# GpSimd's log differences of a head group: one instruction of 2048 columns in place of four of 512

## The chip, the cores and the metric

One core of one Trainium2 chip runs the whole program. The metric is the device time of one execution in microseconds (us), the median of several runs; lower is better.

## The reference, cut to what matters

A decoder layer: self-attention with an angle kernel, cross-attention to a context, and a routed feed-forward part. GpSimd works only in the first of them and in the scatters of the last. What it computes is the middle of this:

```python
q = _l2norm(to_heads(q)); k = _l2norm(to_heads(k))            # 8 batches, 16 heads of 8
cos = jnp.einsum('bhsd,bhtd->bhst', q, k)                     # 256 x 256 for each head
g_dist = jnp.arccos(jnp.clip(cos, -1.0 + EPS, 1.0 - EPS))
attn_score = (1.0 + g_dist) ** (-3.2)
n_c = jnp.sum(attn_score, axis=-2)                            # and n_r
k_tilde = n_r ** -1 * attn_score * n_c ** -1
probs = k_tilde / jnp.maximum(jnp.sum(k_tilde, axis=-1, keepdims=True), 1e-12)
out = jnp.einsum('bhst,bhtd->bhsd', probs, v)
```

The kernel takes the arccosine from ln(1 + c) and ln(1 - c): ScalarE takes both logarithms, GpSimd their difference, ScalarE then Tanh, Arctan, Ln and Exp of it.

## The kernel before

The 8 batches run through a software pipeline of steps; each engine has a fixed list of pieces for a step, and the pieces of one step belong to different batches. The 16 heads of a batch are four groups of four heads, 128 partitions x 2048 columns in `X` and in `L`. For a group, TensorE makes the cosines, VectorE clips them into `X` (L677), ScalarE writes one logarithm to `L` and the other over `X` (L442, L443), GpSimd puts their difference in `L` (L352), and ScalarE goes on once `diff_done` of that group has been raised (L455). ScalarE's four differences of a batch are served in the order 0, 1, 3, 2. VectorE meanwhile has its own list: the sums of squares of the heads of a later batch (L631 to L636), maxima of the cross-attention's scores (L794), statistics of the residual (L603 to L608), and the sums `ncol` of the kernel values (L705).

Of the kernel before, what the change touches and what calls it, by code (L numbers as in the profile page):

```python
# [21 lines left out]
ALU = mybir.AluOpType  # L22
# [91 lines left out]
def build(nc, x, ctx_in, wqkv, bqkv, wout, bout, gam, wq, wk, wks, wv, wo, wr, w1, b1, w2, b2, cst, sel, out):  # L114
    ctx = ExitStack()
    with ctx:
        def sb(name, shape, dt=F32):
            return ctx.enter_context(nc.sbuf_tensor(name, shape, dt))
# [4 lines left out]
        def sem(name):  # L123
            return ctx.enter_context(nc.semaphore(name))
# [52 lines left out]
        X = sb("X", [P, NH, 2, S])  # L177
        L = sb("L", [P, NH, 2, S])
# [76 lines left out]
        ln_done, diff_done, chain, kern_done, vp_ready = ([sem(f"{name}{g}") for g in range(4)] for name in  # L255
                                                          ("ln_done", "diff_done", "chain", "kern_done", "vp_ready"))
# [88 lines left out]
        @block.gpsimd  # L345
        def _(pool):
            @per_batch
            def differences(n, g):
                pool.wait_ge(ln_done[g], n + 1)
                hs = slice(4 * g, 4 * g + 4)  # L350
                for h in range(4 * g, 4 * g + 4):
                    last = pool.tensor_tensor(L[:, h, :, :], X[:, h, :, :], L[:, h, :, :], ALU.subtract)  # L352
                last.then_inc(diff_done[g], 1)


            def step(t):
                differences(t, 0)
                differences(t, 1)
                differences(t, 3)
                differences(t, 2)  # L360

            for t in range(FIRST, LAST):
                step(t)

            pool.wait_ge(dest_ready, 1)
            pool.wait_ge(zeroed, 16)
            for t in range(NT):
                pool.indirect_dma_start(x_slots, bass.IndirectOffsetOnAxis(ap=dest[:, t:t + 1], axis=0),  # L368
                                        tok[:, t, :], None, bounds_check=SLOTS - 1, oob_is_err=False)\
                    .then_inc(scattered, 16)  # L370

            pool.wait_ge(out_done, 64)
            for e in range(1, NE):
                pool.wait_ge(y_stored, e)
                for c, rows in enumerate((P, P, CAP - 2 * P)):
                    pool.indirect_dma_start(out, bass.IndirectOffsetOnAxis(ap=ids[0:rows, e - 1, c:c + 1], axis=0),
                                            yo[0:rows, e % 2, c, :], None, bounds_check=NB * S - 1, oob_is_err=False)\
                        .then_inc(y_saved[e % 2], 16)
# [1049 lines left out]
```

## Time and profile before

| | before |
|---|---|
| time, median of 3 runs | 708.19 us (706.66 to 708.2) |
| time of the profiled execution | 709.23 us |
| its span | 707.4 us |
| TensorE (matmul) busy | 561.7 us, 79% |
| VectorE busy | 526.3 us, 74% |
| ScalarE busy | 493.7 us, 70% |
| GpSimd busy | 202.5 us, 29% |
| GpSimd's differences, L352 | 128 instructions, 166.6 us, 1337 ns each |
| share of TensorE, ScalarE and VectorE in the chain that ended last | 32%, 30%, 23% |

The span is that of the profiled execution from its first to its last instruction. The shares are averages over stages: in the eight pipeline steps with differences, of about 60 us each, ScalarE and VectorE are both busy nine tenths of the time and more, and the last 200 us are the routed part, in which no difference is taken.

### The profile page before, as it was taken

To read this page: it belongs to the slowest core of one execution; us is meant where nothing else is said; L and a number is where in the kernel's file an instruction comes from. 1 tells how busy PE (TensorE), PEld (TensorE's weight loads), DVE (VectorE), ACT (ScalarE), POOL (GpSimd) and SP (SyncE) were. 2 spreads that over 40 slices of the span, in tenths; PEclk is the share of its full clock that TensorE was granted. 3 is DMA by queue.
4 is the path that set the end of the run, shared out by engine and by line. 5 is a ranking of instruction groups with operands and counts; after the bars stand their busy time and mean duration, and the time that the engine had idled before them with its cause. 6 is when DMAs were issued, how large, how long until landed. Compare 5 with 4: busy or idle time off the path is not lost.

```text
span 707.4 us, 11961 instructions
## 1 busy us (share of the span) xinstructions
PE 561.7 (79%) x4646; PEld 329.3 (47%) x4646; DVE 526.3 (74%) x1128; ACT 493.7 (70%) x410; POOL 202.5 (29%) x169
## 2 busy tenths in 40 slices
PE   2425587699799889979979988997898857896994
PEld 0103143355255455544635544554454435664674
DVE  6796878978998998899898889767665238922441
ACT  1099778999999999999999999999811411112110
POOL 0074056008205603800740550280000000035144
PEclk9855557999999999999999999999998986968898
DMA  8600000000000000000000000000026000003500
GB/s 258 131 0 1 0 1 0 1 1 2 0 2 1 1 1 2 1 1 1 2 0 2 1 1 1 1 2 0 2 68 201 1 1 1 2 32 100 166 18 26
DMA packets 15529, 18.34 MB, mean 26 GB/s; under 512 B 1779, under 2 KB 11305, under 8 KB 15474
## 3 DMA queue, kind: packets, MB, share of 16 engines
q1 hardware_dynamic: 14034, 14.93, 7.4%
q0 software_dynamic: 1440, 2.65, 1.1%
q8 instruction: 38, 0.62, 0.4%
q14 instruction: 17, 0.14, 0.1%
HBM read 11.58 MB, written 6.60 MB: 26 GB/s over the span
## 4 chain that ended last, share of the span: by engine, by line
PE 32%; ACT 30%; DVE 23%; issue 5%; DVEq 4%; POOL 2%; PEld 1%; DMA 1%; SPq 0%; ACTq 0%; POOLq 0%; PEldq 0%
ACT L L455 5%; ACT L L461 5%; ACT L L471 5%; ACT L L477 4%; PE psS L1180 4%; ACT E L403 3%; PE psO L1191 3%; DVE X L677 3%; DVE ncol L705 3%; PE psW L1206 3%; DVE negm L794 2%; ACT X L443 2%; PE psW L1128 2%; PE psW L1046 2%; DVEq L692 2%
## 5 line engine op out<-in xcount | busy, mean ns | idle before, releaser
L352 POOL TENSOR_TENSOR L<-X,L 128x512 f32<-128x512 f32 x128 | 166.6, 1337 | 311.3 <-ACT X L443 311.3
L403 ACT ACTIVATE E<-psS 128x1024 f32<-128x1024 f32 x64 | 65.1, 1016 | 30.7 <-PE psS L1180 30.5
L794 DVE TENSOR_REDUCE negm<-psW 128x1 bf16<-128x512 f32 x128 | 81.6, 682 | 6.1 <-PE psW L1151 6.1
L677 DVE TENSOR_SCALAR X<-psC 128x1024 f32<-128x1024 f32 x64 | 77.8, 1216 | 9.1 <-PE psC L1067 7.1
L705 DVE TENSOR_REDUCE ncol<-L 128x8 f32<-128x2048 f32 x32 | 72.9, 2279 | 7.5 <-ACT L L477 7.4
L1180 PE MATMUL psS<-qf,kf 64*128 64x256 f32 x512 | 69.6, 392 | 0.0
L442 ACT ACTIVATE L<-X 128x2048 f32<-128x2048 f32 x32 | 60.8, 1900 | 5.6 <-PE psW L1078 5.4
L471 ACT ACTIVATE L<-L,cols 128x2048 f32<-128x2048 f32 x32 | 63.9, 1995 | 0.1
L1191 PE MATMUL psO<-E,V 128*32 128x256 f32 x1024 | 61.7, 381 | 0.0
L477 ACT ACTIVATE L<-L 128x2048 f32<-128x2048 f32 x32 | 61.0, 1908 | 0.6
L443 ACT ACTIVATE X<-X 128x2048 f32<-128x2048 f32 x32 | 60.6, 1895 | 0.0
L455 ACT ACTIVATE L<-L 128x2048 f32<-128x2048 f32 x32 | 59.6, 1902 | 1.3 <-POOL L L352 1.2
L368 POOL DMA_INDIRECT x_slots<-tok,E x16 | 15.7, 981 | 155.3 <-DVE E L969 150.7
L461 ACT ACTIVATE L<-L 128x2048 f32<-128x2048 f32 x32 | 59.1, 1895 | 0.0
L1180 PEld LDWEIGHTS psS<-qf,kf 64*128 64x128 f32 x512 | 52.7, 197 | 4.6
L1151 PE MATMUL psW<-kf,qf 64*128 64x512 bf16 x128 | 35.5, 400 | 18.4 <-DVE negm L794 11.2
L1067 PE MATMUL psC<-qT,kT 32*128 32x256 f16 x256 | 28.1, 300 | 19.0 <-DVE X L677 18.7
L1078 PE MATMUL psW<-L,vp 128*10 128x256 f32 x512 | 36.9, 413 | 7.2 <-DVE vp L699 7.0
L1191 PEld LDWEIGHTS psO<-E,V 128*32 128x32 f32 x1024 | 30.9, 110 | 25.2 <-issue 7.3
L1173 PE MATMUL psS<-mT,sel_s 64*128 64x512 bf16 x128 | 25.9, 397 | 14.4 <-ACT E L403 12.5
L1091 PE MATMUL psW<-cT,wk_s 128*128 128x256 f32 x64 | 24.1, 461 | 12.3 <-DVE cT L726 7.1
L1151 PEld LDWEIGHTS psW<-kf,qf 64*128 64x128 bf16 x128 | 9.3, 93 | 48.9 <-DVE negm L794 20.6
(197 smaller groups left out, 1010.6 us busy)
## 6 DMA issues: line engine op xcount, KB each, us to landing
x_slots<-aoT SPq DMA_DIRECT2D x1, 2248.8 KB, 13.7
X<-in_w SPq DMA_DIRECT2D x1, 2048.0 KB, 9.8
L<-x_slots SPq DMA_DIRECT2D x7, 257.0 KB, 3.3
out_x<-L SPq DMA_DIRECT2D x4, 256.0 KB, 3.8
tok<-in_x SPq DMA_DIRECT2D x1, 896.0 KB, 6.1
kcs<-in_b SPq DMA_DIRECT2D x1, 512.0 KB, 3.3
L<-x_slots SPq DMA_DIRECT2D x7, 64.2 KB, 3.6
cst_s<-in_cst SPq DMA_DIRECT2D x1, 396.0 KB
```

The costliest lines, as they stand in the source:

```text
L352: last = pool.tensor_tensor(L[:, h, :, :], X[:, h, :, :], L[:, h, :, :], ALU.subtract)
L403: act.activation(E[:, u, :, :, :].rearrange("p h c q -> p h (c q)"), psS[:, :, :], ACT.Exp, scale=XD ** -0.5).then_inc(exps_done, 1)
L443: act.activation(X[:, hs, :, :], X[:, hs, :, :], ACT.Ln, bias=1.0, scale=-1.0).then_inc(ln_done[g], 1)
L455: act.activation(xg, xg, ACT.Tanh, scale=0.25).then_inc(chain[g], 1)
L461: act.activation(xg, xg, ACT.Arctan).then_inc(chain[g], 1)
L471: act.activation(xg, xg, ACT.Ln, bias=cols[:, 0:1], scale=2.0).then_inc(chain[g], 1)
L477: act.activation(xg, xg, ACT.Exp, scale=DECAY).then_inc(kern_done[g], 1)
L677: dve.tensor_scalar(X[:, 4 * g + 2 * pair:4 * g + 2 * pair + 2, :, :].rearrange("p a b c -> p (a b c)"), psC[:, :, :].rearrange("p a b -> ...
L705: dve.tensor_reduce(out=ncol[:, hs, :], in_=L[:, hs, :, :], op=ALU.add, axis=AX)
L794: dve.tensor_reduce(out=negm[:, k // 2 % 2, at:at + 1], in_=w, op=ALU.max, axis=AX, negate=True).then_inc(read, 1)
L1180: mm = pe.matmul(psS[:, h, c * S:(c + 1) * S], kf[rows, pair, at:at + P], qf[rows, pair, :], start=False, stop=True, skip_group_check=True)
L1191: mm = pe.matmul(psO[32 * j:32 * j + 32, part, :], V[:, 2 * half + c, 4 * g + j, 32 * part:32 * part + 32], E[:, 4 * g + 2 * half + j // 2 ...
```

## The change

GpSimd subtracts a group's four heads in one `tensor_tensor` over 128 x 2048, where it issued four over 128 x 512. Operands, order of the groups, waits and the signal per group are the same; the signal hangs on the one instruction.

```diff
             def differences(n, g):
                 pool.wait_ge(ln_done[g], n + 1)
                 hs = slice(4 * g, 4 * g + 4)
-                for h in range(4 * g, 4 * g + 4):
-                    last = pool.tensor_tensor(L[:, h, :, :], X[:, h, :, :], L[:, h, :, :], ALU.subtract)
-                last.then_inc(diff_done[g], 1)
+                pool.tensor_tensor(L[:, hs, :, :], X[:, hs, :, :], L[:, hs, :, :], ALU.subtract).then_inc(diff_done[g], 1)
```

## Rows read from the trace of the kernel before

**Rows 1.** Timeline of one step: start us, length us, engine, line, operation.
```profile
336.40 9.91 POOL L352 TENSOR_TENSOR L<-X,L 128x512 f32<-128x512 f32 x8 [35.38 <-ACT X L443]
...
349.66 11.25 POOL L352 TENSOR_TENSOR L<-X,L 128x512 f32<-128x512 f32 x8 [3.35 <-ACT X L443]
...
355.01 1.03 DVE L631 TENSOR_TENSOR qn<-qk 128x512 f32<-128x512 f32 x1
...
356.89 0.37 DVE L636 TENSOR_SCALAR ss<-ss 128x64 f32<-128x64 f32 x1
```

**Rows 2.** Three lines of VectorE over the span: duration ns min/median/max.
```profile
L631 DVE TENSOR_TENSOR qn<-qk x8: 691/1020/1524, 11.9 to 355.0; 128x512 f32<-128x512 f32 x8
...
L636 DVE TENSOR_SCALAR ss<-ss x8: 195/358/372, 13.4 to 356.9; 128x64 f32<-128x64 f32 x8
...
L608 DVE TENSOR_SCALAR var<-mv x16: 169/170/1090, 104.3 to 576.4; 128x2 f32<-128x2 f32 x16
```

**Rows 3.** Timeline of VectorE later in the same step.
```profile
388.77 2.29 DVE L705 TENSOR_REDUCE ncol<-L 128x8 f32<-128x2048 f32 x1 [1.13 <-ACT L L477]
```

## The prediction

> In the steps where the change acts, ScalarE and VectorE are both nearly full; GpSimd is not the bound. Eight differences take 9.91 us undisturbed, 1.24 us each [rows 1], and ScalarE hardly waits for them, so whatever the single instruction saves in fixed cost lies off the path.
>
> What the change moves is how long GpSimd keeps VectorE out. Some VectorE instructions stretch while a difference runs: L631 from 0.69 to 1.02 and 1.52 us, L636 from 0.20 to 0.36, L608 from 0.17 to 1.09 at worst [rows 2]. In the step shown, L631 begins at 355.01 and takes 1.03, so it waited until 355.35 and ran until 356.04; L636 ends at 357.26, which is 1.22 us, one difference, after that [rows 1]. I read this as exclusion for the length of one instruction, with a turn for the other engine at its end. The pair of groups lasts 11.25 us instead of 9.91 for the same reason [rows 1].
>
> With one instruction of about 4 x 1.24 = 5.0 us, L631 still waits for group 3 to end, group 2 then takes the port at about 356.0, and L636 would wait from 356.89 to about 361.0: some 3.9 us more on VectorE. If L631 comes late, it pays the same wait instead. L608, which hands ScalarE its variance, may lose 0.5 to 1 us too. VectorE's slack behind this is the 1.13 us wait of L705 [rows 3] and little else, so I expect 2.5 to 3.5 us a step to reach the end. Six steps have a sum of squares beside differences: 6 x 3 = 18 us, and about 2 us for L608 and the first step. 708 + 20 = 728 us.
>
> The strongest way to the other side: the port is shared inside a long instruction, VectorE loses nothing new, and the shorter differences spare ScalarE its 1 to 2 us of waiting, which gives 706 us.
>
> I predict 728 us, 8 times in 10 between 712 and 744. Chances: faster by over 0.3% 0.06, within 0.3% 0.10, slower by over 0.3% 0.84.

## The result and the profile after

The kernel with one instruction of 2048 columns a group is slower.

| | before | after |
|---|---|---|
| time, median of 4 runs each | 708.20 us (706.66 to 708.83) | 732.30 us (730.38 to 735.07) |
| ratio | | 1.0347, 95% interval 1.0305 to 1.0388 |
| profiled execution, span | 707.4 us | 728.6 us |
| VectorE busy | 526.3 us | 548.9 us |
| ScalarE busy | 493.7 us | 494.4 us |
| GpSimd busy | 202.5 us | 186.2 us |

GpSimd itself got faster, and VectorE, whose instructions nobody touched, is busy 22.6 us more, about as much as the span grew (21.2 us). Busy time of an instruction holds the time in which it has started and can't go on. The change makes the file two lines shorter, so L629 of the kernel after is L631 of the kernel before, and so on by two.

From the page of the kernel after, its list of the costliest groups, the line of GpSimd's differences, whose idle time is waiting for the logarithms:

```profile
L351 POOL TENSOR_TENSOR L<-X,L 128x2048 f32<-128x2048 f32 x32 | 150.4, 4719 | 348.0 <-ACT X L441 348.0
```

Single lines of the kernel after, as the views by line give them: duration in ns as min/median/max, then first and last start.

```profile
L351 POOL TENSOR_TENSOR L<-X,L x32: 4522/4558/5393, 38.8 to 494.3; 128x2048 f32<-128x2048 f32 x32
...
L629 DVE TENSOR_TENSOR qn<-qk x8: 691/894/5114, 12.1 to 369.7; 128x512 f32<-128x512 f32 x8
...
L631 DVE TENSOR_REDUCE ss<-qn x8: 685/686/687, 12.9 to 374.9; 128x64 f32<-128x512 f32 x8
...
L634 DVE TENSOR_SCALAR ss<-ss x8: 195/195/3634, 13.6 to 375.7; 128x64 f32<-128x64 f32 x8
...
L606 DVE TENSOR_SCALAR var<-mv x16: 169/171/3691, 103.1 to 597.2; 128x2 f32<-128x2 f32 x16
```

The maxima of the same three lines stood at 1.52, 0.37 and 1.09 us before [rows 2]. In what follows, the square is `qn<-qk` (L631 before, L629 after), the maximum is the one with 1e-24, `ss<-ss` (L636 and L634), and the variance is `var<-mv` (L608 and L606). Their shortest lengths, 0.691, 0.195 and 0.169 us, are the same in both kernels; the first three squares and maxima, which met no difference of GpSimd, have them. The reduction between them, L631, has 0.685 to 0.687 us wherever it runs, beside GpSimd too.

The timeline of VectorE and GpSimd in one step (start us, length us, engine, line, operation), kernel after:

```profile
369.75 4.55 POOL L351 TENSOR_TENSOR L<-X,L 128x2048 f32<-128x2048 f32 x1
```

```profile
368.95 0.69 DVE L780 COPY qf<-psW 128x512 f32<-128x512 f32 x1
369.74 5.11 DVE L629 TENSOR_TENSOR qn<-qk 128x512 f32<-128x512 f32 x1
374.93 0.69 DVE L631 TENSOR_REDUCE ss<-qn 128x64 f32<-128x512 f32 x1
375.69 0.20 DVE L634 TENSOR_SCALAR ss<-ss 128x64 f32<-128x64 f32 x1
```

The second difference of the pair fills 369.75 to 374.30. The square is over at 374.85; with its 0.69 us it got going at 374.16, so the end of GpSimd's instruction let it go. In the step before that one, the square comes in just ahead of GpSimd's second instruction, which is stretched by 0.55 us in its turn, and the maximum meets it:

```profile
306.31 5.10 POOL L351 TENSOR_TENSOR L<-X,L 128x2048 f32<-128x2048 f32 x1
```

```profile
306.30 0.69 DVE L629 TENSOR_TENSOR qn<-qk 128x512 f32<-128x512 f32 x1
307.07 0.69 DVE L631 TENSOR_REDUCE ss<-qn 128x64 f32<-128x512 f32 x1
307.83 3.63 DVE L634 TENSOR_SCALAR ss<-ss 128x64 f32<-128x64 f32 x1
```

GpSimd's instruction ends at 311.41 and the maximum at 311.46. The Trainium skill, "SBUF — State Buffer", section "SBUF: two separate sides", calls the port pair of VectorE and GpSimd "an exclusive lock, not a bandwidth split", taken for the whole instruction by whichever starts first, against VectorE's instructions with two SBUF inputs or in a mode with two ports; the two excerpts agree with the length, 4.4 and 3.4 us of waiting under an instruction of 4.5 us. Who starts first they don't settle: in both, the square's record begins 0.01 us ahead of GpSimd's, and it was held in one and ran in the other.

Steps, counted from one start of the first pair of differences to the next (from the timelines of GpSimd), with VectorE's two or three held instructions in the kernel after:

| step after begins at | length before | length after | more | square, maximum, variance after |
|---|---|---|---|---|
| 94.17 | 64.95 | 65.55 | 0.60 | 4.00, 0.20, 0.24 |
| 159.72 | 59.05 | 63.18 | 4.13 | 1.10, 3.63, 1.72 |
| 222.90 | 59.90 | 64.78 | 4.88 | 5.11, 0.20, 0.69 |
| 287.68 | 59.89 | 63.44 | 3.55 | 0.69, 3.63, 0.69 |
| 351.12 | 59.88 | 64.31 | 4.43 | 5.11, 0.20, 0.69 |
| 415.43 | 59.06 | 61.07 | 2.01 | none, none, 1.91 |

From the last start on both kernels take 252.1 us. In the step at 94.17 the two executions differ in more than the hold: ScalarE waits 5.5 us for the matmuls ahead of its copy (1.9 us before), but in the kernel before it waited 4.7 us for its variance there (2.1 us after), and TensorE's granted clock was 0.50 over the first 16 us of the step, where it was 0.91 and then 0.50 after the change. So the 0.60 us is a net of a loss and of time that the kernel before lost otherwise.

The 2.01 us of the step at 415.43 go with TensorE's clock, not with the variance held for 1.91 us, for which ScalarE waits 0.2 us. What ScalarE waits for is further on (ScalarE's timeline and two windows, kernel after):

```profile
460.59 1.02 ACT L401 ACTIVATE E<-psS 128x1024 f32<-128x1024 f32 x1 [1.66 <-PE psS L1178]
```

```profile
451.43:455.43 4.00, 3.28 (x20) 2.40 (x16) 4.00 (x6) 3.97 (x3) 0.00 (x0) 0.60 0.01 4
455.43:459.43 4.00, 4.00 (x20) 3.61 (x20) 3.83 (x7) 3.50 (x3) 0.00 (x0) 0.54 0.00 0
```

The granted clock, the third number from the end, is 0.60 and 0.54; in the kernel before it was 1.00 in the same part of the step. Why it fell there, more than 75 us behind the last hold of the square, stays open.

How the wait reaches the end is in the chain that ended last, kernel after, in order of time (start us, length us, what):

```profile
369.74 5.11 DVE qn L629
...
375.88 0.61 DVE negm L792
376.50 0.04 issue
376.54 0.40 PE psW L1149
376.94 3.47 PE psS L1132 x4
380.40 0.02 issue
380.43 1.02 ACT V L423
```

VectorE's maxima of the cross-attention's scores (`negm`, L792) come late, TensorE waits for them before it can go on in its list to the value projection (L1132), and ScalarE waits for that. The timelines of TensorE and ScalarE, kernel after:

```profile
376.54 0.40 PE L1149 MATMUL psW<-kf,qf 64*128 64x512 bf16 x1 [4.25 <-DVE negm L792]
376.87 3.52 PE L1132 MATMUL psS<-wv_s,lT 128*128 128x512 f32 x4
```

```profile
372.42 3.69 ACT L459 ACTIVATE L<-L 128x2048 f32<-128x2048 f32 x2
380.43 1.02 ACT L423 ACTIVATE V<-psS 128x1024 f32<-128x1024 f32 x1 [4.31 <-PE psS L1132]
```

In the kernel before the same four matmuls begin at 358.24 and take 1.98 us, and ScalarE, busy until 361.39 with what stands ahead of its copy, doesn't wait:

```profile
358.24 1.98 PE L1134 MATMUL psS<-wv_s,lT 128*128 128x512 f32 x4
```

```profile
357.70 3.69 ACT L461 ACTIVATE L<-L 128x2048 f32<-128x2048 f32 x2
361.30 1.00 ACT L425 ACTIVATE V<-psS 128x1024 f32<-128x1024 f32 x1
```

In the kernel before the granted clock was 1.00 over these matmuls (358.2 to 360.3); in the kernel after they take 3.52 us, at a lower clock. Windows of the kernel after (window: length, busy us and count by engine, granted clock, DMA share, GB/s):

```profile
372.30:376.50 4.20, 0.00 (x0) 0.00 (x0) 4.05 (x5) 3.81 (x3) 2.00 (x1) 1.00 0.00 0
376.50:380.40 3.90, 3.86 (x7) 1.15 (x7) 3.50 (x5) 0.00 (x0) 0.00 (x0) 0.59 0.01 2
380.40:384.40 4.00, 3.86 (x16) 1.38 (x16) 3.54 (x7) 3.97 (x3) 0.00 (x0) 0.98 0.00 0
```

TensorE did nothing for 4.2 us at a granted clock of 1.00 (2.4 GHz), then worked at 0.59, which is mostly the lower level of 1.2 GHz, and was back afterwards. The four matmuls of this line took 3.78, 3.78, 3.56 and 3.52 us in the four steps from 159.72 on. The Trainium skill, "TensorE: Matmul & The Clock Gate", Part 1, has the engine fall to 1.2 GHz after it has been idle; the windows agree.

### The profile page after: what moved, and what is told of

It reads as the page before. It is cut to its first block, busy times and chain, and to the rows that moved or that the text cites. A ratio compares the mean times of both kernels' runs of the same rounds, so it can differ in the third digit from the quotient of the medians.

```text
span 728.6 us, 11865 instructions
## 1 busy us (share of the span) xinstructions
PE 564.0 (77%) x4646; PEld 327.4 (45%) x4646; DVE 548.9 (75%) x1128; ACT 494.4 (68%) x410; POOL 186.2 (26%) x73
## 4 chain that ended last, share of the span: by engine, by line
PE 36%; ACT 27%; DVE 22%; issue 6%; DVEq 3%; POOL 3%; PEld 1%; DMA 1%; SPq 0%; POOLq 0%; ACTq 0%; PEldq 0%
ACT L L469 6%; ACT L L475 5%; ACT L L459 4%; PE psS L1178 4%; ACT E L401 4%; PE psO L1189 4%; PE psW L1126 3%; ACT L L453 3%; DVE X L675 3%; PE psW L1204 3%; PE psS L1132 3%; DVE qn L629 2%; ACT V L423 2%; DVE stack L663 2%; DVE negm L792 2%
## 5 line engine op out<-in xcount | busy, mean ns | idle before, releaser
L351 POOL TENSOR_TENSOR L<-X,L 128x2048 f32<-128x2048 f32 x32 | 150.4, 4719 | 348.0 <-ACT X L441 348.0
L792 DVE TENSOR_REDUCE negm<-psW 128x1 bf16<-128x512 f32 x128 | 81.8, 685 | 9.7 <-PE psW L1149 9.7
L459 ACT ACTIVATE L<-L 128x2048 f32<-128x2048 f32 x32 | 59.1, 1896 | 0.0
L423 ACT ACTIVATE V<-psS 128x1024 f32<-128x1024 f32 x16 | 16.2, 1014 | 32.3 <-PE psS L1132 29.9
```

The lines of the kernel that those rows point to most:

```text
L351: pool.tensor_tensor(L[:, hs, :, :], X[:, hs, :, :], L[:, hs, :, :], ALU.subtract).then_inc(diff_done[g], 1)
L459: act.activation(xg, xg, ACT.Arctan).then_inc(chain[g], 1)
L792: dve.tensor_reduce(out=negm[:, k // 2 % 2, at:at + 1], in_=w, op=ALU.max, axis=AX, negate=True).then_inc(read, 1)
```

## The experiments

The theory: some of VectorE's instructions are shut out for the whole length of a GpSimd instruction, and this held time, which grows with that length, is the loss. The rival: the long instruction costs in another way, by its later signal or by slowing all work beside it. A second question is whether a hold of 3 to 4 us in VectorE's list can cost as much as was measured.

### Sums of squares moved away, with 2048 columns and with 512

The edit in both kernels (the first batch's piece stays, since a later load of statistics hangs on it):

```diff
                 queries(t - 1, 0)
-                square_sums(t + 2)
+                if t + 2 == 0:
+                    square_sums(t + 2)
                 maxima(t - 1, 0)
...
                 context_turned(t)
+                if t + 2 > 0:
+                    square_sums(t + 2)
                 maxima(t - 1, 3)
```

With 2048 columns a group:

> The changed kernel (one instruction of 2048 columns a group) with VectorE's sums of squares moved some ten pieces down its list, to where GpSimd is idle; the first batch's stay where they were. Theory, exclusion: VectorE was shut out for the length of a GpSimd instruction, and its two waits in five steps (5.11, 3.63 us and the like) made nearly all of the loss. They are gone here: the square runs in 0.69 us and the maximum in 0.20 us in every step, and the kernel takes 708 to 714 us; what is left of the loss is the wait of the variance of the residual and of the first step. Rival, the long instruction costs by itself (a later signal to ScalarE, a slower port for all of VectorE's work beside it): the order of two short pieces is no matter, and the time stays at 728 us or more.

With 512, the control:

> The control: the same move of the sums of squares with the four instructions of 512 columns. Exclusion: the waits that are spared are 0.3 to 0.8 and 0.17 us a step, so 705 to 709 us, within 1% of the kernel before, and the kernel with 2048 columns and the same order lies less than 7 us above it, where the two lay 24 us apart in the old order. Rival, the move itself makes the kernel faster (the maxima come earlier on VectorE): this kernel gains 10 us or more over the kernel before, and then the recovery with 2048 columns says nothing on exclusion.

Measured: 722.80 us (721.86 to 724.70) with 2048 columns, ratio to the kernel before 1.0182 (1.0127 to 1.0237); 723.12 us (722.34 to 723.60) with 512, ratio 1.0181 (1.0130 to 1.0233); the kernel before, in the same call, 710.25 us. Both expected times were missed, for a reason that neither theory named: the move itself costs 13 us, even with the short instructions, where the rival had it save time. The timeline of VectorE in the kernel with 512 columns shows part of why, two waits for TensorE that the kernel before hasn't there:

```profile
374.42 0.54 DVE L726 TENSOR_SCALAR cT<-psW,gam_s 128x256 f32<-128x256 f32 x1 [2.24 <-PE psW L1037]
375.06 0.69 DVE L631 TENSOR_TENSOR qn<-qk 128x512 f32<-128x512 f32 x1
...
380.81 0.69 DVE L731 TENSOR_TENSOR kcs<-psW,cst_s 128x512 f32<-128x512 f32 x1 [1.03 <-PE psW L1095]
```

What follows: the two kernels, 24.1 us apart in the old order, are 0.3 us apart in this one, where square and maximum run in 0.69 and 0.20 us in both. In sum the length of the GpSimd instruction costs nothing here, where no square stands beside it. The equality is a net: with 2048 columns the first step is 3.3 us longer (54.55 and 51.22 us), and two of the later ones are 1.6 and 1.5 us shorter. And the order changed the balance of the engines as well, so this pair alone doesn't say that the old order with 2048 columns would come back to 708 us without its holds. That needed a run with the old order kept, the next but one.

### Two instructions of 1024 columns

```diff
-                pool.tensor_tensor(L[:, hs, :, :], X[:, hs, :, :], L[:, hs, :, :], ALU.subtract).then_inc(diff_done[g], 1)
+                for h in (4 * g, 4 * g + 2):
+                    last = pool.tensor_tensor(L[:, h:h + 2, :, :], X[:, h:h + 2, :, :], L[:, h:h + 2, :, :], ALU.subtract)
+                last.then_inc(diff_done[g], 1)
```

> Two instructions of 1024 columns a group, all else as in the changed kernel. Exclusion for the length of one instruction: an instruction of 1024 columns takes about 2.4 us, so no VectorE instruction is stretched by more than about 2.4 us, and where the maximum follows a square that waited it waits about 2.4 - 0.85 = 1.5 us; a step loses about a third of what 2048 columns cost, and the kernel takes 711 to 718 us. Rival, exclusion per head group (the port is held until the queue of GpSimd runs dry, or the signal makes the difference): the waits reach 4 to 5 us and the time is 725 us or more. Rival, rate sharing: the stretches don't grow with the length of GpSimd's instruction.

Measured: 714.04 us (712.13 to 722.30, 10 runs), ratio to the kernel before 1.0063 (1.0019 to 1.0107). The single lines, as above (line numbers as before the change):

```profile
L352 POOL TENSOR_TENSOR L<-X,L x64: 2337/2372/3096, 38.9 to 478.7; 128x1024 f32<-128x1024 f32 x64
...
L636 DVE TENSOR_SCALAR ss<-ss x8: 195/1440/1457, 13.7 to 359.5; 128x64 f32<-128x64 f32 x8
...
L608 DVE TENSOR_SCALAR var<-mv x16: 168/170/2041, 101.9 to 579.1; 128x2 f32<-128x2 f32 x16
```

```profile
357.89 0.73 DVE L631 TENSOR_TENSOR qn<-qk 128x512 f32<-128x512 f32 x1
358.69 0.69 DVE L633 TENSOR_REDUCE ss<-qn 128x64 f32<-128x512 f32 x1
359.46 1.45 DVE L636 TENSOR_SCALAR ss<-ss 128x64 f32<-128x64 f32 x1
```

```profile
358.03 2.83 POOL L352 TENSOR_TENSOR L<-X,L 128x1024 f32<-128x1024 f32 x1
```

GpSimd's instruction that begins at 358.03 waits for the square and ends at 360.86; the maximum ends at 360.91. So the maximum takes 0.37, 1.45 and 3.63 us with 512, 1024 and 2048 columns: each time what is left of GpSimd's instruction after the reduction. That fits exclusion for one instruction. It doesn't fit sharing by rate, in which the stretch would not grow with the length, nor exclusion for the whole group, in which it would have reached 4 us and more.

### The same place in VectorE's list, with instructions of another kind

```diff
-                dve.tensor_tensor(sq, qk[:, :, :], qk[:, :, :], ALU.mult)
+                dve.tensor_reduce(out=part[:, 0:64], in_=qk[:, :, :].rearrange("p c (g d) -> p (c g) d", d=DH), op=ALU.add, axis=AX)
                 dve.drain()
+                one = ones32[:, 0:DH].rearrange("p (a d) -> p a d", a=1)
                 dve.tensor_reduce(out=ss[:, :, :, :].rearrange("p c k h -> p (c k h)"),
-                                  in_=sq.rearrange("p c (g d) -> p (c g) d", d=DH), op=ALU.add, axis=AX)
+                                  in_=one.to_broadcast([P, 4 * NH, DH]), op=ALU.add, axis=AX)
                 dve.drain()
-                dve.tensor_scalar(ss[:, :, :, :], ss[:, :, :, :], 1e-24, None, ALU.max).then_inc(ss_ready, 1)
+                dve.tensor_reduce(out=part[:, 64:72], in_=one.to_broadcast([P, 8, DH]), op=ALU.add, axis=AX).then_inc(ss_ready, 1)
```

> The changed kernel, VectorE's order kept, but the three instructions of the sums of squares replaced by reductions with one source and nearly the same lengths. Left out: the squares and the floor of 1e-24; the heads are scaled by the constant 8 ** -0.5 instead of by their own lengths. In the changed kernel's trace the reduction between the square and the maximum ran in 0.69 us beside GpSimd, as it does alone. Exclusion of some kinds of VectorE instruction for the length of one of GpSimd: no stretch is left at this place, and the time comes back to 708 to 714 us, the rest above 708 being the stretched variances of the residual. Rival, the long GpSimd instruction costs wherever VectorE works beside it: replacing the kind of three short instructions does nothing, 728 us or more.

Measured: 710.44 us (705.29 to 714.61, 10 runs) beside 710.24 us of the kernel before in the same call, ratio 1.0001 (0.9967 to 1.0036). The loss is gone, with GpSimd's instruction of 2048 columns and VectorE's order untouched. (With 10 and 13 runs the interval is 0.35% to either side, so some 2.5 us could be left or gained.) VectorE at this place:

```profile
350.46 0.69 DVE L630 TENSOR_REDUCE part<-qk 128x64 f32<-128x512 f32 x1
351.22 0.69 DVE L633 TENSOR_REDUCE ss<-ones 128x64 f32<-128x512 f32 x1
351.98 0.22 DVE L636 TENSOR_REDUCE part<-ones 128x8 f32<-128x64 f32 x1
```

All three run at their length alone, while GpSimd works from 345.12 to 355.03, and the step from 331.85 to 391.74 lasts 59.89 us, as before. The four full steps, which took 59.05, 59.90, 59.89 and 59.88 us in the kernel before and 63.18, 64.78, 63.44 and 64.31 us in the changed kernel, take 59.28, 59.88, 59.88 and 59.89 us here. The variance, which was not edited, is still held, up to 3.68 us, and costs next to nothing: the step after them, with a variance of 1.91 us as in the changed kernel, takes 59.30 us (59.06 before, 61.07 in the changed kernel). The step ahead of them takes 59.02 us where the kernel before took 64.95; the granted clock over its first 8 us is 0.91 here and 0.50 there, so that step compares badly between single executions.

### A delay of the same size put into the kernel before

```diff
             def square_sums(n):
+                if n >= 3:
+                    for c, rep in ((0, 4), (1, 2)):
+                        dve.tensor_reduce(out=idle[:, c, 0:rep], in_=wk_s[:, :].rearrange("p (a d) -> p a d", a=1).to_broadcast([P, rep, INNER]),
+                                          op=ALU.add, axis=AX)
                 dve.drain()
```

> The kernel before, four instructions of 512 columns a group, with 3.4 us of VectorE work that reads only constants (reductions of 2048 and 1024 columns) put ahead of the square, in the five steps in which the changed kernel's trace has VectorE held there (2.8 to 3.9 us a step more than before). Theory: the held time of VectorE passes nearly whole to the end, since its list is full up to the maxima that TensorE and then ScalarE wait for; so a plain delay of that size does the same, 5 x 3.4 = 17 us, 722 to 728 us. Rival, VectorE's slack takes up most of such a delay and the loss of the changed kernel comes from something else: 708 to 716 us.

Measured: 730.69 us (729.35 to 731.47), ratio 1.0278 (1.0228 to 1.0327), 20.5 us above the 710.24 us of the kernel before; a little above the expected range. The reductions took 2.28 and 1.21 us, some 3.4 us a step together, 17 us in five steps. The last four of those steps are 3.9, 5.5, 4.8 and 4.7 us longer than before, and ScalarE waits at the same place:

```profile
382.47 1.02 ACT L426 ACTIVATE V<-psS 128x1024 f32<-128x1024 f32 x1 [4.56 <-PE psS L1139]
```

```profile
378.40:382.40 4.00, 4.00 (x7) 1.21 (x6) 3.18 (x5) 0.00 (x0) 0.00 (x0) 0.50 0.00 0
```

The window is that of the four matmuls: the granted clock is 0.50, 1.2 GHz, after TensorE had waited. So a bare delay of VectorE at this place, with the short GpSimd instructions, makes a loss of this size, with the slower matmuls in it, by itself.

## Why the prediction was right

The measured 732.3 us (708.2 before) lie within the forecast of 728 us (712 to 744). The mechanism was right; the sum came as close as it did partly by luck, since the count of steps was too high and a term that was left out, TensorE's clock, made up for it.

**GpSimd is not the bound, and what it saves is worth nothing.** Right. A group's differences went from 4.96 us to 4.52 us, and ScalarE's waits for them, 1.2 us in the whole kernel before, vanished; the kernel still became 24 us slower. The Trainium skill, "GPSIMD Engine Reference", section 3.1, has 4497 ns for a `tensor_tensor` of 2048 float32 columns (an addition); the shortest subtraction here took 4522 ns.

**The main cause: some of VectorE's instructions wait for the end of GpSimd's instruction, so a four times longer instruction holds them about four times as long, and the held time reaches the end of the kernel.** The forecast read this from stretched instructions beside the short differences; it is right, and shown from both sides. The instructions are those of the sums of squares of the heads: the square (a `tensor_tensor` with both inputs in SBUF, 0.69 us long) and, after a reduction that is never held, the maximum with 1e-24 (a `tensor_scalar` in place, 0.20 us). In five steps one of them was held, and they took up to 5.11 and 3.63 us. With them replaced by single-source reductions of about the same length at the same place, 2048 columns cost nothing (ratio to before 1.0001, 0.9967 to 1.0036), and the four full steps of the pipeline took 59.3 to 59.9 us, as before the change (59.1 to 59.9), not 63.2 to 64.8. With two instructions of 1024 columns a group the maximum took 1.45 us and the kernel 714.0 us. And 3.4 us of other work put into VectorE's list there in five steps, with the short differences kept, gave 730.7 us.

**The size of one hold.** The forecast had 3.9 us more at the maximum, from a GpSimd instruction of 4 x 1.24 = 5.0 us; with 4.52 us it was 3.26 us more where the maximum paid (0.37 to 3.63 us). It had also said that the square pays instead if it comes late, and in three steps of five it did, with a hold of up to 4.42 us: GpSimd's second instruction had begun 1.1 us before it once, and within 0.01 us of it twice.

**Number of steps.** The forecast counted six steps at 3 us. There were five with a sum of squares beside differences, and the first of them, with 4.00 us for the square, was only 0.6 us longer than in the kernel before. What hid the hold there isn't settled: in the traced execution of the kernel before, TensorE's granted clock was 0.50 over the first 16 us of that step and ScalarE lost 4.7 us waiting for a variance, 2.1 us after the change. So the count was too high by two steps, one miscounted and one that didn't show.

**What a step loses.** The forecast let VectorE's slack take something and put 2.5 to 3.5 us a step at the end; the four full steps lost 4.13, 4.88, 3.55 and 4.43 us. This is the term that was mis-sized, and what it lacked was the clock of TensorE. While VectorE was held, TensorE had nothing to do for 4.2 us, and then it worked at a granted clock of 0.59: four matmuls that ScalarE waits for took 3.52 us instead of 1.98, 1.5 us a step. The sum for one step comes out: in the kernel before, the matmuls ran from 358.24 to 360.22 and ScalarE was free for the copy of their result at 361.39, so 1.17 us were in hand; in the kernel after they began at 376.87, with ScalarE free at 376.11, which is 3.91 us later against ScalarE, and took 1.54 us longer; 3.91 + 1.54 - 1.17 = 4.28 us, and the trace has a wait of 4.31 us. With the plain delay of 3.4 us in place of the hold the same four matmuls took 3.78 us in the last of the five steps. The two errors, fewer steps and more in each, nearly cancelled: 17.0 us in four steps and 0.6 in the first, where 18 were forecast. That is luck.

**The variance of the residual and the first step.** Put at 2 us together. The first step, where a subtraction of head halves took 5.0 us, grew by 1.1 us (54.22 to 55.34 us). The variance, a `tensor_scalar` of 128 x 2 values that ScalarE needs, was held as forecast, up to 3.69 us, but what it cost lies near nothing: where it took 3.69 us the step didn't grow, and where it took 1.91 us ScalarE waited 0.2 us for it. The step with the 1.91 us did grow, by 2.0 us, but in the kernel with single-source reductions it took only 0.24 us more than before the change, with the variance held just as long; the trace of the changed kernel has ScalarE waiting 1.66 us there for matmuls at a granted clock of 0.54 to 0.60, which was 1.00 in the kernel before. Why the clock fell there no run shows. So this part of the sum, too, came out near its size for another reason than the one given.

**The strongest way to the other side, that the port is shared inside a long instruction,** did not happen; the holds of the square and the maximum ended with GpSimd's instruction, to within 0.2 us, at 512, 1024 and 2048 columns.

## What to carry to other kernels

Before GpSimd's instructions are merged, look in the timeline at what VectorE runs beside them: an instruction with two SBUF inputs, or a `tensor_scalar` from SBUF to SBUF, that is stretched at times may be being shut out. In this kernel its longest hold was one GpSimd instruction (4.42 us of waiting under one of 4.55 us), so the length of that instruction is a setting of VectorE's latency, not only of GpSimd's overhead. Here merging won 0.44 us a group on an engine with two thirds of its time free and cost 24 us. A hold can also reach further than its length where TensorE waits behind it: add what the next matmuls lose at the lower clock, here 1.5 us a step. And before the growth of a step is put down to what is held in it, look for what its bound engine waited for: the held variance cost nearly nothing here. Moving the held instructions elsewhere in VectorE's list was no cure by itself, as with the sums of squares ten pieces later the kernel took 722.8 us, and 723.1 us with the short differences.

## What the runs showed of the hardware that was not expected

- A `tensor_scalar` on 128 x 2 values, 0.17 us alone, took up to 3.69 us beside a GpSimd instruction of 2048 columns: its smallness didn't spare it.
- A VectorE instruction that had been waiting for 0.3 us or more got in between two GpSimd instructions that follow each other without a wait (a square at 512 and at 2048 columns). Where the square and GpSimd's second instruction began within 0.01 us of each other, the square got in once and was held twice. Getting in helped little, since the maximum was held then: square and maximum together took 4.32 us, against 5.31 us where the square was held.
- After one idle stretch of TensorE of 4.2 us the following 3.9 us ran at a mean granted clock of 0.59, and the clock was at 0.98 in the 4 us after that.
- VectorE's single-source reductions (0.69 us) and those of its instructions that read PSUM ran at their usual length beside GpSimd throughout the steps shown.
